# A gated scan mixer: a new order of its steps, a third slot, and a 0/1 product in two rounded passes

### What is the reference?

```python
x = x + _L1_conv_ref(_ln_c(x), ...)

def _L1_conv_ref(x, W_in, W_conv, b_conv, dt_bias, A_log, D_param, gamma, beta, W_out):
    zxbcdt = xf @ W_in
    ...
    dt = jax.nn.softplus(zxbcdt[..., D_INNER + CONV_DIM:] + dt_bias)
    xBC = conv 3x3 per channel (xBC, W_conv) + b_conv
    xBC = jax.nn.silu(xBC)
    A = -jnp.exp(A_log)
    y, _ = ssd_minimal_discrete(x_inner * dt[..., None], A[None, None, :] * dt, B_state, C_state, CHUNK)
    y = y + x_inner * D_param[None, None, :, None]
    y = layer norm of y over its 192 channels, times gamma, plus beta
    y = y * jax.nn.silu(z)
    y = y @ W_out

# inside ssd_minimal_discrete
L = jnp.exp(segsum(A))            # decay between each two tokens of a chunk
Y_diag = jnp.einsum('bclhn,bcshn,bhcls,bcshp->bclhp', Cm, Bm, L, X)
new_states = jnp.einsum('bhzc,bchpn->bzhpn', decay_chunk, states)
```

### Which lines change?

The second mixer's steps are put in another order on TensorE, VectorE, ScalarE and GpSimd. A quad is transposed seven steps ahead in place of three, and three slots hold the split rows. The 0/1 product takes its right side as a rounded part and a remainder, in two accumulating float32r passes; VectorE makes the two parts for a quad (`a_parts`), and one GpSimd op a row spreads both, so that it writes 768 elements a partition in place of 384, into two buffers in place of four. The gate values get three buffers, the row sums of the second norm are taken row by row, and some tiles move in memory. The diff, cut to its core:

```diff
-SLOTS = 2
+SLOTS = 3
...
-HEAD, TAIL = 2 * Q, SIDE // 2
+HEAD, TAIL = 3 * Q, SIDE // 2
...
+        rr_flat = sb("spread_steps", [P, NEXP * HID], F32R)
...
+        later_r = later_r[:, 0, :]
...
-        szt = part(2, 2, BANK)
+        szt = part(3, 2, BANK)
...
-        xd = part(2, Q, NH, HD)
+        xd = xn_flat[:, 2 * Q * D:2 * Q * D + 2 * Q * INNER].rearrange("p (c q h e) -> p c q h e", c=2, q=Q, e=HD)
         g4 = part(2, BANK)
-        rr = w1[:, :].rearrange("p (q h t) -> p q h t", q=Q, h=NH)
+        rr = rr_flat[:, :].rearrange("p (k n m) -> p k n m", k=2, n=2)
+        a_parts = part(Q, 2, NH)
...
-        T_AHEAD, U_LAG = 3, 11
+        T_AHEAD, U_LAG = 7, 11
         BETWEEN = (T_AHEAD + U_LAG) // Q + 1
...
+            ch.done(pool.tensor_copy(later_r, later))
...
             def steps_from(g, c, i):
-
                 if i == 0:
                     pool.wait_ge(s["a"], g * NQ + (c + 1))
-                need(pool, s["d_pe"], g * SIDE + (Q * c + i + 1 - Q))
+                need(pool, s["d_pe"], g * SIDE + (Q * c + i - 1))
                 pool.tensor_tensor(
-                    rr[:, i, :, :], av[:, c % 2, i, :].unsqueeze(2).to_broadcast([P, NH, SIDE]),
-                    tri.unsqueeze(1).to_broadcast([P, NH, SIDE]), ALU.mult).then_inc(s["r"], 1)
+                    rr[:, i % 2, :, :].rearrange("p n (h t) -> p (n h) t", t=SIDE), a_parts[:, i, :, :].rearrange("p n h -> p (n h)").unsqueeze(2).to_broadcast([P, 2 * NH, SIDE]),
+                    tri.unsqueeze(1).to_broadcast([P, 2 * NH, SIDE]), ALU.mult).then_inc(s["r"], 1)
             def scaled(c, dst, by, done):
                 xs = xbc[:, c % 2, :, 0:INNER].rearrange("p q (h e) -> p q h e", e=HD)
@@ -665,19 +671,21 @@
                 if (i := row(g, r, 6)) is not None:
                     decayed(g, i)
                 if (c := quad(g, r, 4)) is not None:
+                    pool.wait_ge(s["cv_ev"], Q * c + Q)
+                    scaled(c, xd, d_par.unsqueeze(1).to_broadcast([P, Q, NH]), "xd")
                     steps_from(g, c, 0)
+                if (c := quad(g, r, 5)) is not None:
                     steps_from(g, c, 1)
-                if (c := quad(g, r, 5)) is not None:
                     scaled(c, xdt, dt[:, c % 2, :, :], "xdt")
-                    pool.wait_ge(s["w"], g * NQ + (c + 1))
+                    pool.wait_ge(s["w"], c + 1)
                     scaled(c, xw, wdt[:, :, :], "xw")
+                if (c := quad(g, r, 10)) is not None:
+                    scale_and_bias(pool, ch, Q, c + 1, y_norm)
+                if (c := quad(g, r, 6)) is not None:
                     steps_from(g, c, 2)
-                    scaled(c, xd, d_par.unsqueeze(1).to_broadcast([P, Q, NH]), "xd")
-                if (c := quad(g, r, 6)) is not None:
+                if (c := quad(g, r, 7)) is not None:
                     steps_from(g, c, 3)
-                if (c := quad(g, r, 9)) is not None:
-                    scale_and_bias(pool, ch, Q, c + 1, y_norm)
-                if (k := quad(g, r, -6)) is not None:
+                if (k := quad(g, r, 2 - T_AHEAD - 4)) is not None:
                     scale_and_bias(pool, ch, Q, LN_MIX1 + k + 1, token_norm)
...
-            def shift_rest(g, k):
+            def shift_rest(g, k, pieces):
                 here = x3[:, :, 0, k % SLOTS, :]
-                moved(x3[third[3], :, 1, k % SLOTS, :], here[third[1]], 1)
-                for n, half in enumerate((0, 1, 0)):
-                    ins = moved(rest[third[n], k % SLOTS, :].unsqueeze(1), here[third[2], half:half + 1], 1)
-                ins.then_inc(s["x3"], 1)
+                for n in pieces:
+                    if n == 0:
+                        moved(x3[third[3], :, 1, k % SLOTS, :], here[third[1]], 1)
+                    else:
+                        half = (0, 1, 0)[n - 1]
+                        ins = moved(rest[third[n - 1], k % SLOTS, :].unsqueeze(1), here[third[2], half:half + 1], 1)
+                        if n == 3:
+                            ins.then_inc(s["x3"], 1)
...
             def step(g, r):
                 if (i := row(g, r, 0)) is not None:
                     conv_tanh(g, i)
-                if (c := quad(g, r, 10)) is not None:
-                    apply_norm(lambda n: u4[:, n, :], lambda n: yy[:, c % 2, n, :], moments_y, s["rstd_y"], c + 1, s["u"])
-                if (k := quad(g, r, -5)) is not None:
-                    rows_of = xr[:, k // NQ, k % NQ * Q:(k % NQ + 1) * Q, :]
-                    apply_norm(lambda n: xn[:, k % 2 * Q + n, :], lambda n: rows_of[:, n, :], moments, rstd_ready, LN_MIX1 + k + 1, s["ln"])
-                if (k := quad(g, r, 1 - T_AHEAD)) is not None:
-                    shift_rest(g, k)
                 if (c := quad(g, r, 5)) is not None:
                     decays(g, c)
-                if (c := quad(g, r, U_LAG)) is not None:
-                    affine(g, c, 0)
                 if (q := quad(g, r, 4)) is not None:
                     z_tanh(g, q, 0)
-                if (q := quad(g, r, 5)) is not None:
-                    z_tanh(g, q, 1)
-                if (c := quad(g, r, U_LAG)) is not None:
+                if (c := quad(g, r, U_LAG + 1)) is not None:
                     affine(g, c, 1)
                 if (k := quad(g, r, -T_AHEAD)) is not None:
                     spread(g, k)
-                if (i := row(g, r, 5)) is not None:
-                    pair_decay(g, i)
-                if (k := quad(g, r, -T_AHEAD)) is not None:
-                    shift_most(g, k)
+                if (q := quad(g, r, 5)) is not None:
+                    z_tanh(g, q, 1)
+                if (c := quad(g, r, 10)) is not None:
+                    apply_norm(lambda n: u4[:, n, :], lambda n: yy[:, c % 2, n, :], moments_y, s["rstd_y"], c + 1, s["u"])
+                if (c := quad(g, r, U_LAG)) is not None:
+                    affine(g, c, 0)
                 if (q := quad(g, r, 3)) is not None:
                     act.wait_ge(s["raw"], g * NQ + (q + 1))
                     act.activation(sp[:, 1, :], sp[:, 0, :], ACT.Exp, scale=-1.0).then_inc(s["exp_dt"], 1)
+                if (k := quad(g, r, 3 - T_AHEAD)) is not None:
+                    shift_rest(g, k, (0,))
+                if (i := row(g, r, 5)) is not None:
+                    pair_decay(g, i)
+                if (k := quad(g, r, 3 - T_AHEAD)) is not None:
+                    shift_rest(g, k, (1, 2, 3))
+                if (k := quad(g, r, 1 - T_AHEAD)) is not None:
+                    shift_most(g, k)
+                if (k := quad(g, r, 2 - T_AHEAD - 4)) is not None:
+                    rows_of = xr[:, k // NQ, k % NQ * Q:(k % NQ + 1) * Q, :]
+                    apply_norm(lambda n: xn[:, k % 2 * Q + n, :], lambda n: rows_of[:, n, :], moments, rstd_ready, LN_MIX1 + k + 1, s["ln"])
...
-                    slot = (h + y) // Q % SLOTS
+                    slot = (i + y) // Q % SLOTS
...
                 pe.wait_ge(s["r"], g * SIDE + (i + 1))
-                pe.matmul(bank(4)[:, 0:NH * SIDE], later, rr[:, i % Q, :, :].rearrange("p a b -> p (a b)"), start=True, stop=True).then_inc(s["d_pe"], 1)
+                pe.matmul(bank(4)[:, 0:NH * SIDE], later_r, rr[:, i % 2, 0, :], start=True, stop=False)
+                pe.matmul(bank(4)[:, 0:NH * SIDE], later_r, rr[:, i % 2, 1, :], start=False, stop=True).then_inc(s["d_pe"], 1)
...
             def step(g, r):
                 if (i := row(g, r, 0)) is not None:
                     conv(g, i)
-                if (c := quad(g, r, U_LAG)) is not None:
-                    u_columns(g, c, 0)
+                if (c := quad(g, r, 5)) is not None:
+                    sums(g, c)
                 if (q := quad(g, r, 4)) is not None:
                     z_columns(g, q, 0)
+                if (i := row(g, r, 6)) is not None:
+                    scan(g, i)
                 if (q := quad(g, r, 5)) is not None:
                     z_columns(g, q, 1)
                 if (k := quad(g, r, -T_AHEAD)) is not None:
                     to_columns(g, k)
-                if (i := row(g, r, 6)) is not None:
-                    scan(g, i)
-                if (c := quad(g, r, 5)) is not None:
-                    sums(g, c)
-                if (c := quad(g, r, U_LAG)) is not None:
-                    u_columns(g, c, 1)
                 if (c := quad(g, r, 14)) is not None:
                     project(g, c)
+                if (c := quad(g, r, U_LAG)) is not None:
+                    u_columns(g, c, 0)
+                if (c := quad(g, r, U_LAG + 1)) is not None:
+                    u_columns(g, c, 1)
                 if (i := row(g, r, 5)) is not None:
                     pairs(g, i)
...
+                elif n == 13:
+                    ch_series.wait()
+                    ch_series.done(dve.tensor_tensor(av[:, q % 2, :, :], dt[:, q % 2, :, :], neg_a.unsqueeze(1).to_broadcast([P, Q, NH]), ALU.mult))
+                elif n == 14:
+                    ch_series.wait()
```

(118 more changed lines are left out.)

### What does the profiler show before the change?

The page is one execution under the profiler, slowest core; times in us unless marked ns, Lnnn a source line. Parts: engine busy times, 40 slices in busy tenths (PEclk is TensorE's granted clock), DMA queues, the critical chain, the costliest instruction groups (busy, mean ns, idle before and its releaser), DMA issues.

```text
span 2728.1 us, 66251 instructions
## 1 busy us (share of the span) xinstructions
PE 2003.4 (73%) x26354; PEld 1633.2 (60%) x26354; DVE 1524.1 (56%) x4901; ACT 1167.8 (43%) x2192; POOL 1244.9 (46%) x1252
## 2 busy tenths in 40 slices
PE   3666433169999668898888888889885332499997
PEld 2555423157777557777777777777764232377775
DVE  4887742235666455565656555555555443266665
ACT  2332111056777544444444444444422110377775
POOL 2111255546877623343333333333331555477766
PEclk8777555579999878888888888888875555699999
DMA  6100011356666430000000000000000112566663
GB/s 137 39 20 20 17 52 53 133 169 193 208 205 205 127 71 3 3 3 2 3 3 3 3 3 3 3 3 3 2 3 6 47 52 67 176 205 210 206 201 124
DMA packets 99383, 203.48 MB, mean 75 GB/s; under 512 B 53158, under 2 KB 58911, under 8 KB 99096
## 3 DMA queue, kind: packets, MB, share of 16 engines
q10 hardware_dynamic: 21312, 102.00, 11.2%
q1 hardware_dynamic: 56024, 59.20, 8.1%
q0 software_dynamic: 21760, 38.33, 4.0%
HBM read 148.85 MB, written 52.58 MB: 74 GB/s over the span
## 4 chain that ended last, share of the span: by engine, by line
PE 38%; DVE 9%; ACT 8%; issue 5%; another core or an unknown queue 3%; DMA 1%; POOL 1%; SPq 0%; ACTq 0%; POOLq 0%; DVEq 0%
PE ps L1050 9%; PE ps L940 4%; PE ps L941 4%; PE ps L942 4%; ACT rounded L792 3%; PE ps L1082 3%; PE ps L1096 2%; ACT xn L834 2%; ACT arena L834 2%; PE ps L1053 1%; DVE arena L1171 1%; PE ps L972 1%; PE ps L1093 1%; DVE stats_y L1297 1%
## 5 line engine op out<-in xcount | busy, mean ns | idle before, releaser
L1050 PE MATMUL ps<-rounded 128*128 128x224 f32 (+1 forms) x2256 | 392.1, 321 | 67.6 <-ACT rounded L792 52.8
L1050 PEld LDWEIGHTS ps<-rounded 128*128 128x128 f32 x2256 | 345.6, 224 | 119.1 <-ACT rounded L792 76.8
L940 PE MATMUL ps<-rounded 97*128 97x512 f32 (+2 forms) x952 | 391.0, 411 | 11.2 <-issue 5.1
L941 PE MATMUL ps<-rounded 97*128 97x512 f32 (+2 forms) x952 | 376.7, 396 | 0.0
L942 PE MATMUL ps<-rounded 97*128 97x512 f32 (+2 forms) x952 | 376.1, 395 | 0.0
L572 POOL DMA_INDIRECT rows<-arena x256 | 246.7, 964 | 219.1 <-DVEq L1564 143.5
L770 ACT ACTIVATE rounded<-ps 128x512 fp32r<-128x512 f32 x444 | 267.4, 602 | 171.1 <-PE ps L942 141.8
L1631 DVE TENSOR_TENSOR rounded<-arena,rounded 128x512 fp32r<-128x512 f32 x296 | 221.9, 750 | 202.2 <-ACT arena L771 185.2
L604 POOL TENSOR_TENSOR rounded<-arena,rounded 128x512 fp32r<-128x512 f32 x148 | 192.4, 1300 | 170.9 <-DVE arena L1614 96.9
L771 ACT ACTIVATE arena<-ps 128x512 f32<-128x512 f32 x444 | 266.9, 601 | 0.0
L972 PE MATMUL ps<-gw,arena 97*128 97x4 f32 x512 | 113.2, 346 | 176.3 <-issue 104.9
(11 more groups left out here) (237 smaller groups left out, 4108.1 us busy)
## 6 DMA issues: line engine op xcount, KB each, us to landing
rounded<-weights_by_expert ACTq DMA_DIRECT2D x148, 673.0 KB
arena<-rows SPq DMA_DIRECT2D x74, 392.0 KB
rows<-xn SPq DMA_DIRECT2D x17, 392.0 KB
residual<-in_x SPq DMA_DIRECT2D x16, 384.0 KB, 6.4
residual<-after_ffn SPq DMA_DIRECT2D x16, 384.0 KB, 6.0
weights_by_expert<-rounded SPq DMA_DIRECT2D x8, 672.0 KB, 3.2
rows<-arena POOLq DMA_INDIRECT x256
after_ffn<-arena POOLq DMA_INDIRECT x148
```

What stands on the lines that cost most here:

```text
L940: pe.matmul(dst, left[0], right[0], start=start, stop=False)
L941: pe.matmul(dst, left[1], right[0], start=False, stop=False)
L1050: pe.matmul(dst[:, 0:w], x3[:, x_part, n, slot, tokens], wtap[:, w_part, n, y + 1, 0:w], start=(y == 0 and n == x_part == w_part == 0), st ...
```

### What were the times without the change?

| | |
|---|---|
| median of three runs | 2728.49 us (2727.02 to 2729.85) |
| profiled execution | 2729.93 us, span 2728.1 us |
| busy in the span: TensorE, VectorE, GpSimd, ScalarE | 2003.4, 1524.1, 1244.9, 1167.8 us |
| mean granted TensorE clock | 0.797 of full speed |

### Faster or slower?

The kernel after takes 2591.27 us (median of four runs, 2581.03 to 2606.95), the kernel before 2729.17 us (2727.02 to 2730.74). The ratio is 0.95, with a 95% interval of 0.9451 to 0.9549: 137.9 us less. The profiled execution took 2589.33 us, its span 2587.5 us, the granted TensorE clock was 0.81 of full speed on average (before 0.797).

The account below looks back on a forecast made before the run. TensorE was taken as the bound. Gains of 2.0 us (product), 2.5 us (waits) and 1.5 us (clock) made 6.0 us a quad, 32 times: 192 us, giving 2536 us, between 2460 and 2620.

Parts of the forecast that it names:

- the product: Second mixer's 0/1 product: two rounded passes take about 0.35 us a row against 0.84, saving 2.0 us a quad.
- waits: TensorE's waits for ScalarE's shifted rows and VectorE's masked product, 3.9 us a quad; 2.5 us of it to be saved.
- the clock: Conv matmuls run slowly after TensorE's waits; 1.5 us a quad of about 2.5 us counted as won back.
- The other engines have room: GpSimd's four spreading ops double, VectorE gets two small ops more and becomes some 75% busy; part of gain lost there.
- The shifted rows' wait: Conv's wait for ScalarE, 17.6 us in nine quads, should vanish with rows transposed seven steps ahead into three slots.
- the wait for the masked product: The scan's wait for VectorE, 17.1 us in nine quads; a third of it counted as saved.
- three slow groups: Three groups of six conv matmuls after waits, 1.62 us each against 0.66 elsewhere, make the row about 2.5 us longer.
- the quad that it read as 33.64 us: Spacing of two conv batches in the second mixer, taken as one quad; 32 quads cost about 1,076 us.
- The slower outcome: New order makes TensorE wait in every row; quad grows by 3.5 us, kernel about 2840 us; chance of slower 0.05.

### Why the total fell into the forecast range while one of its terms had the wrong sign

The main cause: the new order of the steps removes TensorE's long waits and the stretches at a low clock behind them, and that is worth 190 us; the product in two rounded passes takes 54 us of it back, because it doubles GpSimd's op and VectorE waits for GpSimd. With the order and slots alone, and the product left as one float32 matmul, the kernel took 2537.0 us, against 2727.3 us before and 2591.3 us with both.

- **The forecast.** It was 2536 us, with 2460 to 2620 us as its range; 2591.27 us lies inside. It added three gains per quad of four rows: 2.0 us from the product, 2.5 us from waits, 1.5 us from the clock. The first came out with the opposite sign (54 us lost where 64 were counted) and the other two too small (190 us where 128 were counted). The errors cancelled in part: that the total lies inside the range is in part luck.
- **The product (priced at 64 us gained; wrong, and the step that failed).** It was costed by TensorE's time alone. The size was off first: the two passes take 0.37 + 0.18 us, not 0.35, against 0.84 us, so TensorE saves 0.29 us a row, 37 us in 128 rows. Then the saving did not reach the end: put alone into the old order, the product made the kernel 43 us slower (2770.8 us). The op that GpSimd needs for it grew from 384 to 768 elements; with it cut to 384 again, so that the rounded part enters twice and the remainder is left out, and with TensorE and VectorE given the same instructions, the kernel took 2537.5 us, 54 us less than the kernel after.
- **"The other engines have room" (wrong).** GpSimd's and VectorE's shares of busy time were read as if the two were independent. VectorE's share came out about as forecast, 77% between 1450 and 1600 us for "some 75%", and yet the product cost 54 us; the profile counts the time in which an op is held as busy (1.77 us for one masked product). VectorE's 128x384 masked product of two SBUF tensors took 0.978 us on average after the change. With one operand left in PSUM, where ScalarE's exponential then writes it, and nothing else changed, it took 0.557 us, and the kernel 2545.1 us, 46 us less than the kernel after. This agrees with the Trainium skill, page SBUF — State Buffer, section "Who interferes with whom": a VectorE instruction with two SBUF inputs contends with a GpSimd instruction that reads SBUF, and the later one blocks until the first is done. Which op is held depends on the order: with the product alone in the old order the masked product took 0.564 us, but two 128x4 norm ops ahead of the shifted rows and the gate's input took 1.44 and 1.28 us on average in place of 0.15. And a long op costs only where TensorE waits for it: with the new order and the float32 matmul the masked product averaged 0.815 us, and TensorE waited 1.6 us for it in 750.
- **Where TensorE's 0.29 us a row went.** With GpSimd's op narrow, the two passes and the float32 matmul gave the same time (2537.5 and 2537.0 us). The trace of the former shows TensorE waiting 17.9 us in 700 us for the second part of the time steps, which the float32 form doesn't need, and no such wait in the latter: 0.7 us a quad of the 1.16 us saved. The matmuls that wait, the decay sums, read only the unsplit values; they wait for the second part because its op posts the semaphore that they wait on. That this wait ate the saving is read from the traces; no run took it away alone.
- **The waits and the clock (right in kind, priced too low).** They were priced at 4.0 us a quad, 128 us; the order and slots gave 190 us. The shifted rows' wait vanished, as forecast. An estimate from the traces of the kernel before and of the new order with the float32 matmul, 1100 to 1800 us: the quad shrank from 32.4 to 25.9 us, TensorE's idle time in it from 3.9 to 0.7 us (12.0% and 2.8%), and the rest, 3.3 us, is the same matmuls at a higher granted clock, 0.85-0.88 before and 0.97-1.00 then. So the waits gave 3.2 us where 2.5 were counted, and the clock 3.3 where 1.5 were; the clock is the term most too small. But transposing earlier, alone in the old order, gave only 45 us: the wait for the masked product stayed (18.7 us in 300 us) and the clock still fell behind it, the projection taking 3.42 us at 0.53 of full clock; over the stage the clock stayed at 0.85-0.89. The new order with transposing as late as before gave 158 us. Of the wait for the masked product a third was counted; from 17.1 us in 300 us it fell to 4.7 us after the change, and further where GpSimd's op was narrow. The waits had been counted as if each had its own price. In these runs the clock rose only where both long waits were gone or short; that it is the last of them whose removal counts is read from that, and no run removed the second one alone. Two sums were a little short as well: the forecast's own figures give 2.6 us of waits and 2.9 us for three slow groups, and the quad that it read as 33.64 us averages 32.4.
- **The slower outcome** (TensorE waiting in every row, about 2840 us) didn't come. The longest stall seen in the chain after, 1500 to 1560 us, was one behind GpSimd: 1.66 us at a masked product, after which a projection took 3.70 us at half clock and not 1.96 at full clock.

Which of the moved steps gives how much of the 158 us, and what the third slot gives alone, was not tried.

### What carries over to other kernels?

Price an op that moves work to GpSimd by what VectorE does meanwhile, above all where GpSimd's wide SBUF op can meet a VectorE op with two SBUF operands on the path: here the VectorE op that started second waited for the end of the first, even one of four elements (1.44 us in place of 0.15). Leaving one operand in PSUM freed the op here (0.978 to 0.557 us, 46 us of the run). Price a wait together with the clock behind it: here the clock gave as much as the waits (3.3 and 3.2 us a quad). Removing one of two long waits left the clock where it was and gave 45 us; the order that removed both gave 190 us.

### What did the runs show of the hardware that was not expected?

- With the product alone in the old order, a VectorE op over four elements took 1.44 us in place of 0.15 us when it started behind a GpSimd multiplication of 768 elements. The next one took 0.15 us, and the one behind it met the next GpSimd op and took 1.46 us: the two engines alternated.
- The same happened to an op with one SBUF input: in the kernel after, VectorE's addition of a constant to 128x48 values (L1236) took 0.937 us on average, before 0.174 us. One ran from 1103.97 to 1105.18 us, while a 768-element product of GpSimd ran from 1103.33 to 1105.14 us.

```profile
L1236 DVE TENSOR_SCALAR arena<-arena 128x48 f32<-128x48 f32 x27 | 25.3, 937 | 0.0
L1203 DVE TENSOR_TENSOR arena<-arena,ps 128x192 f32<-128x192 f32 x106 | 37.5, 354 | 2.7
L1321 DVE BATCH_NORM_STATS2 stats_y<-arena 128x6 f32<-128x192 f32 x105 | 36.6, 348 | 0.0
```

  Ops with a PSUM operand (L1203) and the statistics over one SBUF input (L1321) kept their 0.35 us. The Trainium skill, page SBUF — State Buffer, section "Who interferes with whom", has the constant's case too, where such an op runs in a 2-port mode; the op that ends with GpSimd's agrees, but no row shows the mode.
- GpSimd loses as well: its 768-element products over a quad's inputs took 1.493 us on average before, and 1.567 and 1.727 us after (into two different tensors). The one at 1103.33 us started inside a masked product of VectorE (1103.13 to 1103.78 us) and took 1.81 us.
- Not every GpSimd op held VectorE: beside a 128x4 power on GpSimd, 1.01 us from 1100.91 us, a VectorE op with two SBUF inputs (L1226) that started at 1101.12 us took its usual 0.20 us.
- The kernel after scatters by 1.0% (2581 to 2607 us), the kernel before by 0.14% in the same four rounds, but by 0.6% in seven others. That GpSimd's and VectorE's ops meet in another way in each run may be the reason; it was not tested.
